# Softmax over the edges of a graph: steps of 16 channels, a PSUM input in every VectorE operation of the loop, and maxima stored for one late gather

## The chip, the cores and the metric

The kernel runs on one core of one Trainium2 chip. The metric is device time in microseconds (us) of the whole launch; the median of three runs of the kernel before is 4719.56 us.

## What is computed

Two layers of a graph network run on 6250 nodes with 64 channels and 206250 edges, sorted by their destination. Only the second layer's core concerns this change: a softmax over the edges of each destination node, per channel.

```python
def _L1_gnn_ref(features, W_lin, b_lin, W_out, b_out, src, dst):
    ef = jnp.concatenate([features[src], features[dst]], axis=-1)
    att = jax.nn.relu(ef @ W_lin.T + b_lin)
    mx = jax.ops.segment_max(att, dst, num_segments=n_nodes)
    ex = jnp.exp(att - mx[dst])
    den = jax.ops.segment_sum(ex, dst, num_segments=n_nodes)
    alpha = ex / den[dst]
    new_features = jax.ops.segment_sum(alpha * ef, dst, num_segments=n_nodes)
    return new_features @ W_out.T + b_out
```

The logit of an edge is A[src] + B[dst], where A and B are rows of one product per node; the kernel makes those tables once and gathers rows of them.

## The kernel before

The kernel has five phases, each a block that all engines leave together: `setup_phase`, `sum_phase` (the first layer), `node_phase` (the tables of the second layer), `softmax_phase` and `end_phase`. The change is in `softmax_phase`, with three small tables of indices that are written in `setup_phase`.

The edges, padded to 206336, lie as 128 partitions of T = 1612 edges each, in order of destination. The softmax phase walks along them in CHUNKS2 = 52 chunks of K2 = 31 edges a partition. Tiles of a chunk are laid out as channel by edge, with one column in front of each channel's 31 (K1 = 32): that column takes the carry from the chunk before, so that one scan over 64 x 32 columns runs along all channels. `m.same` is 1 where an edge has the destination of the edge before it, and 0 where a new node begins. A scan multiplies its running value by the mask before it adds (or takes the maximum with) the next element, so it restarts at each new node.

Per chunk:

- **GpSimd (POOL)** issues 31 indirect gathers (line 927), one per edge column: each fetches, for 128 edges, a row of 128 numbers (A and the node features) of the table `tab2` into `ah_src`, of which there are two. Ahead of a chunk's gathers it waits until VectorE has used the buffer two chunks before (`q_ready`).
- **SyncE** loads `vin`, the rows of `v` that hold B at each node's first edge and zeros elsewhere, and stores the finished sums (`rows2`) to HBM.
- **ScalarE** spreads `m.same` over the 64 channels into `mask2` (line 936), turns `vin` into `b_run` (941), makes the weights in three activations (945, 947, 949), and turns the sums into rows (955, 956).
- **TensorE** adds B and the gathered A into the logits `zb_ps` by two matmuls with the identity for each of four blocks of 16 channels (1137, 1138), once the whole chunk has been gathered and VectorE has done with the old logits.
- **VectorE** waits for the logits of all 64 channels, puts the carry of the maximum in front (1022), scans for the running maximum `mx` (1025), writes the step of the maximum (1029) and the argument of the weight (1030); spreads B of the next chunk over its edges by four scans (1016); keeps the maximum of the partition's first node (`first_max`, 1035 to 1040); multiplies the weights with the gathered rows (1047), masks the steps (1055), and scans the sums `den` and `num` (1062, 1066).

A partition's first node may have begun in the partition before. So behind the loop the last values of each partition are turned, scanned over the partitions and turned back, and combined with the first node's own maximum `m.seg_m` (1112 to 1117). Then the end phase gathers the sums of each node (line 1189, 49 gathers).

VectorE's `pair` sets the order of its work by hand; the first two and last two chunks are written out and the others run as a hardware loop:

```python
attention(k, q)
if not (last and q == 1):
    spread_b(k + 1, 1 - q, False)
    first_max(k)
weighted(k, q)
scale_step(k)
sums(k, first and q == 0)
```

Of the operands of VectorE's large operations, `wt` and `zb` are PSUM; `mask`, `b_run`, `mx`, `pw`, `qs`, `fm`, `den`, `num`, `m.first` and the gathered `ah_src` are SBUF.

## Time and profile before

| | us |
|---|---|
| median of three runs (4717.26 to 4724.69) | 4719.56 |
| the profiled execution | 4715.51 |
| its span | 4713.7 |
| POOL busy | 3565.5 |
| VectorE busy | 3147.7 |
| TensorE busy | 2073.8 |
| ScalarE busy | 1812.0 |
| the softmax loop's gathers, first to last | 2200 |

The span runs from the first to the last instruction of the profiled execution. The phases differ in what limits them, so each is read by itself: a group of instructions by line shows how long one takes and what the engine waited for ahead of it, and the timeline shows what ran beside it. POOL's busy time counts the issue of a gather, not its landing; the time between two gathers is listed as idle, released by "issue" where the profile shows nothing that it waited for.

### The profile page before, as it was taken

The numbers are of one execution on the slowest core, as the hardware profiler recorded it, in microseconds if no ns is written. First come the engines' busy times: TensorE is split into PE (matmuls) and PEld (weight loads), VectorE is DVE, ScalarE is ACT, GpSimd is POOL, SyncE is SP. The second block draws the span as 40 slices with busy tenths as digits, with TensorE's granted clock in tenths as the row PEclk, the third lists the DMA queues.
The fourth block names the chain that finished last, engine by engine and source line by source line (L and its number), as shares of the span: only waits on it lengthen the run. The fifth ranks groups of instructions, "written<-read, shape, count | busy, mean of one in ns | idle before, by whom it ended". The sixth has DMA issues, their size and how long they took to land. (4 is left out here: it accounts for less than half of the span.)

```text
span 4713.7 us, 26727 instructions
## 1 busy us (share of the span) xinstructions
PE 2073.8 (44%) x6449; PEld 974.3 (21%) x6449; DVE 3147.7 (67%) x3501; ACT 1812.0 (38%) x1469; POOL 3565.5 (76%) x3380
## 2 busy tenths in 40 slices
PE   3767765555555655555612222222222222223325
PEld 1333322222222322223600000000000000000004
DVE  5766655555555655546438777877778777877777
ACT  2333333333333333333224434444343444444432
POOL 5777777777777777776777777777777777777764
PEclk8887877777777777777556666566666666566666
DMA  5445454544444544543123333333333333333322
GB/s 177 140 140 155 134 153 148 144 143 148 140 147 148 145 142 148 147 141 109 53 68 125 126 127 107 118 125 126 121 105 125 126 126 109 116 125 126 126 89 72
DMA packets 176008, 599.97 MB, mean 127 GB/s; under 512 B 70224, under 2 KB 70604, under 8 KB 157407
## 3 DMA queue, kind: packets, MB, share of 16 engines
q1 hardware_dynamic: 67313, 433.45, 27.3%
q0 software_dynamic: 107904, 165.16, 14.0%
q10 hardware_dynamic: 750, 0.93, 0.1%
q8 instruction: 12, 0.20, 0.0%
q14 instruction: 29, 0.24, 0.0%
HBM read 379.96 MB, written 219.34 MB: 127 GB/s over the span
## 5 line engine op out<-in xcount | busy, mean ns | idle before, releaser
L392 POOL DMA_INDIRECT h_src<-h_tab,idx x1612 | 1704.0, 1057 | 519.7 <-issue 483.6
L927 POOL DMA_INDIRECT ah_src<-tab,sources x1612 | 1709.1, 1060 | 491.1 <-issue 491.1
L1137 PE MATMUL zb_ps<-b_run,ident 128*128 128x496 f32 x416 | 290.2, 788 | 1600.1 <-DMA ah_src<-tab,sources 1600.1
L427 PE MATMUL hw<-w,spef 128*128 128x128 f32 x3224 | 556.9, 324 | 569.8 <-DVE msg L603 569.1
L479 ACT ACTIVATE lg<-zc 64x512 f32<-64x512 f32 x434 | 260.0, 599 | 1103.8 <-DVE zc L577 1093.6
L413 PE MATMUL z<-rbf,w1h 128*64 128x512 f32 x868 | 539.0, 709 | 323.5 <-DVE spef L586 247.5
L427 PEld LDWEIGHTS hw<-w,spef 128*128 128x128 f32 x3224 | 473.6, 225 | 989.1 <-issue 658.6
L600 DVE TENSOR_TENSOR msg<-h_src,hw 128x256 f32<-128x256 f32 x434 | 235.9, 544 | 614.9 <-DMA h_src<-h_tab,idx 611.7
L955 ACT COPY rows<-den 128x1984 f32<-128x1984 f32 x52 | 197.9, 3805 | 815.6 <-DVE num L1066 815.6
L577 DVE TENSOR_SCALAR zc<-z,b1h 64x512 f32<-64x512 f32 x434 | 305.6, 704 | 285.4 <-PE z L413 277.7
L1137 PEld LDWEIGHTS zb_ps<-b_run,ident 128*128 128x128 f32 x416 | 101.1, 258 | 1864.3 <-issue 1058.7
L1138 PE MATMUL zb_ps<-ah_src,ident 128*128 128x496 f32 x416 | 381.5, 1007 | 0.0
L1022 DVE COPY zb_ps<-mx 128x64 f32<-128x64 f32 x52 | 13.9, 267 | 488.0 <-PE zb_ps L1138 488.0
L493 ACT COPY rows<-run 128x1664 f32<-128x1664 f32 x62 | 213.5, 3444 | 262.1 <-DVE run L613 262.1
L586 DVE SCALAR_TENSOR_TENSOR spef<-z,b1h,lg 64x512 f32<-64x512 f32 x434 | 301.8, 695 | 6.3 <-ACT lg L481 6.1
L945 ACT ACTIVATE wt_ps<-wt_ps 128x1984 f32<-128x1984 f32 x52 | 94.0, 1808 | 463.0 <-DVE wt_ps L1029 463.0
L481 ACT ACTIVATE lg<-lg 64x512 f32<-64x512 f32 x434 | 260.1, 599 | 13.7
L1016 DVE TENSOR_TENSOR_SCAN b_run<-mask,b_run 128x512 f32<-128x512 f32 x208 | 238.4, 1207 | 3.1 <-issue 1.3
L613 DVE TENSOR_TENSOR_SCAN run<-mask,msg 128x1728 f32<-128x1728 f32 x62 | 233.1, 3759 | 4.6
L1062 DVE TENSOR_TENSOR_SCAN den<-wt_ps,pw 128x2048 f32<-128x2048 f32 x52 | 230.0, 4423 | 4.7
L1025 DVE TENSOR_TENSOR_SCAN mx<-mask,zb_ps 128x2048 f32<-128x2048 f32 x52 | 229.8, 4420 | 1.8
L1066 DVE TENSOR_TENSOR_SCAN num<-wt_ps,qs 128x2048 f32<-128x2048 f32 x52 | 228.7, 4397 | 0.0
(211 smaller groups left out, 3117.6 us busy)
## 6 DMA issues: line engine op xcount, KB each, us to landing
rbf<-in_rbf_t SPq DMA_DIRECT2D x62, 1664.0 KB
s<-rows SPq DMA_DIRECT2D x52, 1984.0 KB, 7.8
spef<-in_ef_t SPq DMA_DIRECT2D x62, 832.0 KB, 7.0
v<-zeros SPq DMA_DIRECT2D x62, 832.0 KB
s<-rows SPq DMA_DIRECT2D x62, 832.0 KB, 3.5
vin<-v SPq DMA_DIRECT2D x52, 992.0 KB, 10.4
h_src<-h_tab,idx POOLq DMA_INDIRECT x1612, 2.4
ah_src<-tab,sources POOLq DMA_INDIRECT x1612
```

Source lines behind the costliest of these rows:

```text
L392: nc.gpsimd.indirect_dma_start(g[q][:, t, :], None, d.h1_tab, bass.IndirectOffsetOnAxis(idx[q][:, t:t + 1], 0)).then_inc(arrived, 16)
L413: nc.tensor.matmul(z[j % 2][:, 0:n], m.w1h[:, :], rbf[q][:, col:col + n], start=True, stop=True).then_inc(s.z_ready, 1)
L427: nc.tensor.matmul(out[:, t, :], spef[q][:, col:col + P], m.w23[:, :], start=(t == 0), stop=False, skip_group_check=True)
L479: nc.scalar.activation(lg[j % 2][:, 0:n], zc[j % 2][:, 0:n], ACT.Exp).then_inc(s.exp_ready, 1)
L481: nc.scalar.activation(lg[j % 2][:, 0:n], lg[j % 2][:, 0:n], ACT.Ln, bias=1.0).then_inc(s.log_ready, 1)
L577: nc.vector.tensor_scalar(zc[j % 2][:, 0:n], z[j % 2][:, 0:n], m.b1h[:, 0:1], 14.0, ALU.add, ALU.min).then_inc(s.z_clamped, 1)
L586: nc.vector.scalar_tensor_tensor(spef[q][0:C, col:col + n], z[j % 2][:, 0:n], m.b1h[:, 0:1], lg[j % 2][:, 0:n], ALU.add, ALU.max).then_inc ...
L600: nc.vector.tensor_tensor(out, g[q][:, t0:t1, :].rearrange("p t c -> p c t"), hw[j % 2][:, 0:t1 - t0, 0:C].rearrange("p t c -> p c t"), AL ...
L927: nc.gpsimd.indirect_dma_start(g[k % 2][:, t, :], None, d.tab2, bass.IndirectOffsetOnAxis(m.sources[:, k * K2 + t:k * K2 + t + 1], 0)).the ...
L1016: nc.vector.tensor_tensor_scan(flat(b_run[q][:, part, :]), flat(mask[q][:, part, :]), flat(b_run[q][:, part, :]), 0.0, ALU.mult, ALU.add). ...
L1137: nc.tensor.matmul(zb[:, part, 1:], m.ident[:, :], b_run[q][:, part, 1:], start=True, stop=False)
L1138: last = nc.tensor.matmul(zb[:, part, 1:], m.ident[:, :], g[q][:, :, part].rearrange("p t c -> p c t"), start=False, stop=True)
```

## The change

The loop's unit of work becomes a step of 16 channels: the logits, the weights and the sums of a chunk are made in four steps, and each engine's program is written out for all 52 chunks. In every large VectorE operation of the loop one input now lies in PSUM: the weights `pw`, the products `qs`, and a second copy of the mask (`mask_ps`, 16 channels wide, the same for all four steps) move there, `wt` moves to SBUF. `mx`, `den` and `num` become pairs of buffers, the gathers have three (G2). The carry of the maximum comes in by a small matmul, the carry of `den` by a copy on ScalarE. `first_max` goes: SyncE stores each chunk's `mx` to HBM (`maxima`), VectorE finds ahead of the loop in which chunk and column the partition's first node ends, and behind the loop one gather fetches that chunk's 64 x 32 maxima, of which the column is picked (a product with a one-hot row and a maximum).

```diff
-        g = [sb(f"ah_src{q}", [P, K2, 2 * C]) for q in range(2)]
+        g = [sb(f"ah_src{r}", [P, K2, 2 * C]) for r in range(G2)]
...
+        wt = [sb(f"wt{r}", [P, CB, K1]) for r in range(2)]
+        mask = [sb(f"mask2_{q}", [P, CB, K1]) for q in range(2)]
+        bank = lambda name: pb(name, [P, BANK])[:, :].rearrange("p (c t) -> p c t", t=K1)
+        mask_ps = [bank(f"mask_ps{q}") for q in range(2)]
+        zb = [bank(f"zb_ps{r}") for r in range(2)]
+        pw = [bank(f"pw_ps{r}") for r in range(2)]
+        qs = bank("qs_ps")
...
+            def store_max(k):
+                sp.wait_ge(s.mx_ready, BLOCKS * (k + 1))
+                sp.dma_start(max_rows[:, k, :], flat(mx[k % 2])).then_inc(s.mx_stored[k % 2], 16)
...
             for k in range(CHUNKS2):
                 if k + 2 < CHUNKS2:
                     load_b(k + 2)
-                store(k)
+                if k:
+                    store_sums(k - 1)
+                store_max(k)
...
+            pool.wait_ge(s.first_found, 1)
+            pool.wait_ge(s.q_ready, BLOCKS * (CHUNKS2 - 1))
+            for q in range(2):
+                pool.wait_ge(s.mx_stored[q], 16 * CHUNKS2 // 2)
+            nc.gpsimd.indirect_dma_start(first_row, None, d.maxima,
+                                         bass.IndirectOffsetOnAxis(first_i[:, 0:1], 0)).then_inc(s.first_row_in, 16)
...
+            for k in range(CHUNKS2):
+                if k + 1 < CHUNKS2:
+                    spread_mask(k + 1)
+                weights(k, 0)
+                if k:
+                    sums_to_rows(k - 1, den, slice(0, C), s.den_copied)
+                weights(k, 1)
+                if k:
+                    num_to_rows(k - 1)
+                weights(k, 2)
+                weights(k, 3)
+                if k + 2 < CHUNKS2:
+                    turn_b(k + 2)
...
+                nc.vector.tensor_tensor_scan(run, flat(mask_ps[k % 2]), run, 0.0, ALU.mult, ALU.add).then_inc(s.b_ready, 1)
...
+                nc.vector.tensor_tensor_scan(flat(own), flat(mask[k % 2]), flat(logit), 0.0, ALU.mult, ALU.max).then_inc(s.mx_ready, 1)
...
+                nc.vector.tensor_tensor(step[:, :, 1:], step[:, :, 1:], mask_ps[k % 2][:, :, 1:], ALU.mult).then_inc(s.w_ready, 1)
...
+                nc.vector.tensor_tensor(qs[:, :, 1:], share[:, :, 1:],
+                                        g[k % G2][:, :, C + c.start:C + c.stop].rearrange("p t c -> p c t"), ALU.mult).then_inc(s.q_ready, 1)
...
+            for k in range(CHUNKS2):
+                if k + 1 < CHUNKS2:
+                    carry_b(k + 1)
+                for b in range(BLOCKS):
+                    attention(k, b)
+                    if k + 1 < CHUNKS2:
+                        fill_b(k + 1, b)
+                    if b:
+                        sums(k, b - 1)
+                sums(k, BLOCKS - 1)
...
+            dve.wait_ge(s.first_row_in, 16)
+            ch.then_wait(nc.vector.tensor_tensor(picked[:, :, :], first_row.rearrange("p (c t) -> p c t", t=K1),
+                                                 first_one[:, :].unsqueeze(1).to_broadcast([P, C, K1]), ALU.mult))
+            ch.then_wait(nc.vector.tensor_reduce(m.seg_m[:, :], picked[:, :, :], AX.X, ALU.max))
...
+                nc.tensor.matmul(out[:, :, 1:], m.ident[:, :], b_run[k % 2][:, c, 1:], start=True, stop=False, skip_group_check=True)
+                nc.tensor.matmul(out[:, :, 0:1], m.ident[:, :], mx[1 - k % 2][:, c, K2:K1], start=False, stop=False, skip_group_check=True)
+                pe.wait_ge(s.gather2_in[k % G2], 16 * K2 * (k // G2 + 1))
+                nc.tensor.matmul(out[:, :, 1:], m.ident[:, :], g[k % G2][:, :, c].rearrange("p t c -> p c t"),
+                                 start=False, stop=True, skip_group_check=True).then_inc(s.z2_ready, 1)
```

On VectorE, the body of the softmax loop, one chunk from the step of its maximum to its first sum, before (`ah_src` are the gathered rows, `fm` belongs to `first_max`; a scan is printed as SCALAR_TENSOR_TENSOR):

```order
L1029 TENSOR_TENSOR wt_ps<-zb_ps,mx 128x64x31
L1030 SCALAR_TENSOR_TENSOR pw<-zb_ps,mx 128x64x31
L1013 COPY b_run<-b_run 128x64
L1016 SCALAR_TENSOR_TENSOR b_run<-mask_1,b_run 128x512 x4
L1035 TENSOR_TENSOR fm<-mx,first 128x992 x2
L1038 TENSOR_REDUCE fm_max<-fm 128x64
L1040 TENSOR_TENSOR seg_m<-seg_m,fm_max 128x64
L1047 TENSOR_TENSOR qs<-pw,ah_src 128x16x31 x4
L1049 COPY pw<-den 128x64
L1050 COPY qs<-num 128x64
L1055 TENSOR_TENSOR wt_ps<-wt_ps,same 128x64x31
L1062 SCALAR_TENSOR_TENSOR den<-wt_ps,pw 128x2048
```

The same place now, the second step of a chunk with the sums of the step ahead of it:

```order
L1078 SCALAR_TENSOR_TENSOR mx<-mask_1,zb_ps 128x512
L1081 TENSOR_TENSOR wt<-zb_ps,mx 128x16x31
L1082 SCALAR_TENSOR_TENSOR pw_ps<-zb_ps,mx 128x16x31
L1071 SCALAR_TENSOR_TENSOR b_run<-mask_ps,b_run 128x512
L1087 TENSOR_TENSOR wt<-wt,mask_ps 128x16x31
L1090 TENSOR_TENSOR qs_ps<-pw_ps,ah_src 128x16x31
L1092 COPY qs_ps<-num 128x16
L1096 SCALAR_TENSOR_TENSOR den<-wt,pw_ps 128x512
L1099 SCALAR_TENSOR_TENSOR num<-wt,qs_ps 128x512
```

The scans are cut in four, the sums of a step stand one step behind its maximum, the rows of `fm` are gone, and the operations that read two SBUF tiles (1016, 1035, 1047) have become 1071 and 1090 with a tile whose name ends in `_ps`, in PSUM.

On ScalarE, the body of the loop in a chunk before:

```order
L945 ACTIVATE wt_ps<-wt_ps 128x64x31
L947 ACTIVATE pw<-pw 128x64x31
L949 ACTIVATE wt_ps<-wt_ps 128x64x31
L936 COPY mask_1<-same 128x64x31
L941 COPY b_run<-vin 128x64x31
L955 COPY rows<-den 128x31x64
L956 COPY rows<-num 128x31x64
```

And now, the first two steps of a chunk (the other two have the same rows of 978 to 985, and `b_run` behind them):

```order
L964 COPY mask_ps<-same 128x16x31
L965 COPY mask_0<-same 128x16x31
L978 ACTIVATE wt<-wt 128x16x31
L980 ACTIVATE pw_ps<-pw_ps 128x16x31
L983 COPY pw_ps<-den 128x16
L985 ACTIVATE wt<-wt 128x16x31
L991 COPY rows<-den 128x31x64
L978 ACTIVATE wt<-wt 128x16x31
L980 ACTIVATE pw_ps<-pw_ps 128x16x31
L983 COPY pw_ps<-den 128x16
L985 ACTIVATE wt<-wt 128x16x31
L991 COPY rows<-num 128x31x64
```

The copies of the sums to rows now belong to the chunk before, and stand ahead of the activations of the second and the third step.

## Rows read from the trace of the kernel before

**Rows 1.** The page: busy time by engine, and GB/s in 40 slices.
```profile
PE 2073.8 (44%) x6449; PEld 974.3 (21%) x6449; DVE 3147.7 (67%) x3501; ACT 1812.0 (38%) x1469; POOL 3565.5 (76%) x3380
...
GB/s 177 140 140 155 134 153 148 144 143 148 140 147 148 145 142 148 147 141 109 53 68 125 126 127 107 118 125 126 121 105 125 126 126 109 116 125 126 126 89 72
```

**Rows 2.** Groups by line: busy us, mean ns | idle us before, what ended it.
```profile
L927 POOL DMA_INDIRECT ah_src<-tab,sources x1612 | 1709.1, 1060 | 491.1 <-issue 491.1
L392 POOL DMA_INDIRECT h_src<-h_tab,idx x1612 | 1704.0, 1057 | 519.7 <-issue 483.6 <-DMA idx<-in_src 28.9 <-DVE msg L603 7.3
...
L1137 PE MATMUL zb_ps<-b_run,ident 128*128 128x496 f32 x416 | 290.2, 788 | 1600.1 <-DMA ah_src<-tab,sources 1600.1
...
L1016 DVE TENSOR_TENSOR_SCAN b_run<-mask,b_run 128x512 f32<-128x512 f32 x208 | 238.4, 1207 | 3.1 <-issue 1.3
...
L955 ACT COPY rows<-den 128x1984 f32<-128x1984 f32 x52 | 197.9, 3805 | 815.6 <-DVE num L1066 815.6
...
L1047 DVE TENSOR_TENSOR qs<-pw,ah_src 128x496 f32<-128x496 f32 x208 | 194.8, 996 | 3.7 <-ACT pw L947 1.9
...
L1035 DVE TENSOR_TENSOR fm<-mx,first 128x992 f32<-128x992 f32 x104 | 117.8, 1172 | 0.2 <-DVE tail L1088 0.2
L1029 DVE TENSOR_TENSOR wt_ps<-zb_ps,mx 128x1984 f32<-128x1984 f32 x52 | 116.1, 2232 | 1.8
...
L945 ACT ACTIVATE wt_ps<-wt_ps 128x1984 f32<-128x1984 f32 x52 | 94.0, 1808 | 463.0 <-DVE wt_ps L1029 463.0
...
L1022 DVE COPY zb_ps<-mx 128x64 f32<-128x64 f32 x52 | 13.9, 267 | 488.0 <-PE zb_ps L1138 488.0
```

**Rows 3.** Stretches: length, busy us (instructions) of PE, PEld, DVE, ACT, POOL; clock, DMA, GB/s.
```profile
2396.00:2425.00 29.00, 0.00 (x0) 0.00 (x0) 0.00 (x0) 1.64 (x1) 21.91 (x24) 0.50 0.30 87
3029.50:3071.40 41.90, 11.87 (x16) 3.92 (x16) 33.32 (x22) 18.30 (x7) 32.45 (x32) 0.63 0.35 111
```

**Rows 4.** Timeline of one chunk: start, length in us, engine, line, operation.
```profile
3029.81 4.42 DVE L1025 TENSOR_TENSOR_SCAN mx<-mask,zb_ps 128x2048 f32<-128x2048 f32 x1
...
3033.68 0.94 POOL L927 DMA_INDIRECT ah_src<-tab,sources  x1 [0.30 <-issue]
...
3038.54 0.22 DVE L1013 COPY b_run<-b_run 128x64 f32<-128x64 f32 x1
...
3038.79 4.63 DVE L1016 TENSOR_TENSOR_SCAN b_run<-mask,b_run 128x512 f32<-128x512 f32 x4
...
3041.18 1.88 POOL L927 DMA_INDIRECT ah_src<-tab,sources  x1 [0.30 <-issue]
...
3043.34 2.26 DVE L1035 TENSOR_TENSOR fm<-mx,first 128x992 f32<-128x992 f32 x2
3043.36 1.96 POOL L927 DMA_INDIRECT ah_src<-tab,sources  x1 [0.31 <-issue]
...
3048.15 3.75 DVE L1047 TENSOR_TENSOR qs<-pw,ah_src 128x496 f32<-128x496 f32 x4
...
3051.20 1.52 POOL L927 DMA_INDIRECT ah_src<-tab,sources  x1 [0.30 <-issue]
```

**Rows 5.** Timeline: the first and the last gather of the softmax loop.
```profile
2381.99 3.29 POOL L927 DMA_INDIRECT ah_src<-tab,sources  x1 [0.30 <-issue]
...
4581.03 0.94 POOL L927 DMA_INDIRECT ah_src<-tab,sources  x1 [0.30 <-issue]
```

**Rows 6.** Timeline from the last gather's landing to the end phase.
```profile
4583.63 1.99 PE L1137 MATMUL zb_ps<-b_run,ident 128*128 128x496 f32 x2 [31.09 <-DMA ah_src<-tab,sources]
...
4594.86 0.27 DVE L1022 COPY zb_ps<-mx 128x64 f32<-128x64 f32 x1 [8.72 <-PE zb_ps L1138]
...
4616.46 4.40 DVE L1066 TENSOR_TENSOR_SCAN num<-wt_ps,qs 128x2048 f32<-128x2048 f32 x1
...
4624.44 3.59 ACT L956 COPY rows<-num 128x1984 f32<-128x1984 f32 x1
...
4635.20 0.94 POOL L1189 DMA_INDIRECT agg<-s,last_i  x1 [53.22 <-POOLq L861]
```

More of the change, by code:

```diff
@@ L51 @@
 CHUNKS2 = T // K2
+G2 = 3
 BLOCKS = 4
@@ L930, in _, with spread_mask @@
+            pool.wait_ge(s.first_found, 1)
+            pool.wait_ge(s.q_ready, BLOCKS * (CHUNKS2 - 1))
+            for q in range(2):
+                pool.wait_ge(s.mx_stored[q], 16 * CHUNKS2 // 2)
+            nc.gpsimd.indirect_dma_start(first_row, None, d.maxima,
+                                         bass.IndirectOffsetOnAxis(first_i[:, 0:1], 0)).then_inc(s.first_row_in, 16)
         @block.scalar
         def _(act):
-            def spread(k, q, first):
-                if not first:
-                    act.wait_ge(s.mx_ready, k - 1)
-                nc.scalar.copy(mask[q][:, :, 1:], over_channels(m.same[:, bass.ds(k * K2, K2)])).then_inc(s.mask2_ready, 1)
+            def spread_mask(k):
+                if k >= 2:
+                    act.wait_ge(s.w_ready, BLOCKS * (k - 1))
+                same = over_channels(m.same[:, k * K2:(k + 1) * K2], CB)
+                nc.scalar.copy(mask_ps[k % 2][:, :, 1:], same).then_inc(s.mask2_ready, 1)
+                nc.scalar.copy(mask[k % 2][:, :, 1:], same).then_inc(s.mask2_ready, 1)
@@ L959, in to_rows @@
                 act.sem_inc(s.rows2_ready, 1)
-            def pair(i, first, last):
-                for q in range(2):
-                    k = i * 2 + q
-                    weights(k)
-                    if not last:
-                        spread(k + 2, q, False)
-                    to_rows(k, first and q == 0)
-            act.wait_ge(s.mask2_zero, 2)
-            spread(0, 0, True)
-            spread(1, 1, True)
-            pair(0, True, False)
-            with act.Fori(1, LASTP) as i:
-                pair(i, False, False)
-            pair(LASTP, False, True)
+            act.wait_ge(s.mask2_zero, 4)
+            act.wait_ge(s.carries_zero, 1)
+            spread_mask(0)
+            turn_b(0)
+            turn_b(1)
+            for k in range(CHUNKS2):
+                if k + 1 < CHUNKS2:
+                    spread_mask(k + 1)
+                weights(k, 0)
+                if k:
+                    sums_to_rows(k - 1, den, slice(0, C), s.den_copied)
+                weights(k, 1)
+                if k:
+                    num_to_rows(k - 1)
[3 more added lines that the diff above has]
+                    turn_b(k + 2)
+            sums_to_rows(CHUNKS2 - 1, den, slice(0, C), s.den_copied)
+            num_to_rows(CHUNKS2 - 1)
             def exp_of(ap, n):
@@ L1001, in _ @@
             dve.sem_inc(s.open_h2t_ready, 1)
+            dve.wait_ge(s.bo_in, 16)
+            ch.step(nc.vector.tensor_tensor(m.x[:, :, :], m.x[:, :, :], m.bo[:, :].unsqueeze(1).to_broadcast([P, NB, C]), ALU.add))
             dve.wait_ge(s.b_open_ready, 1)
             nc.vector.tensor_copy(b_run[0][:, :, 0:1], open_ps[:, P:P + C].unsqueeze(2)).then_inc(s.b_carry, 1)
[L1004 to L1017 removed]
@@ L1043, in weighted @@
-            def weighted(k, q):
-                dve.wait_ge(s.pw_ready, k + 1)
-                for part in blocks:
-                    nc.vector.tensor_tensor(qs[:, part, 1:], pw[:, part, 1:],
-                                            g[q][:, :, C + part.start:C + part.stop].rearrange("p t c -> p c t"), ALU.mult).then_inc(s.q_ready, 1)
-                nc.vector.tensor_copy(pw[:, :, 0:1], den[:, :, K2:K1]).then_inc(s.d_carry, 1)
-                nc.vector.tensor_copy(qs[:, :, 0:1], num[:, :, K2:K1]).then_inc(s.n_carry, 1)
@@ L1070, in pair @@
-            def pair(i, first, last):
-                for q in range(2):
-                    k = i * 2 + q
-                    attention(k, q)
-                    if not (last and q == 1):
-                        spread_b(k + 1, 1 - q, False)
-                        first_max(k)
-                    weighted(k, q)
-                    scale_step(k)
-                    sums(k, first and q == 0)
-            spread_b(0, 0, True)
-            pair(0, True, False)
-            with dve.Fori(1, LASTP) as i:
-                pair(i, False, False)
@@ L1085, in _ @@
-            pair(LASTP, False, True)
-            for r, part in enumerate((mx, den, num)):
+            ch.then_wait(nc.vector.tensor_reduce(first_n[:, :], m.first[:, :], AX.X, ALU.add))
+            ch.then_wait(nc.vector.tensor_scalar(ends_at[:, :], m.chunk_end_i[:, :], first_n[:, 0:1], None, ALU.is_lt))
+            ch.then_wait(nc.vector.tensor_reduce(first_chunk[:, :], ends_at[:, :], AX.X, ALU.add))
+            ch.step(nc.vector.tensor_tensor(first_i[:, :], first_chunk[:, :], m.max_base_i[:, :], ALU.add))
@@ new lines, in _ @@
+            for b in range(BLOCKS):
+                fill_b(0, b)
+            for k in range(CHUNKS2):
+                if k + 1 < CHUNKS2:
+                    carry_b(k + 1)
+                for b in range(BLOCKS):
+                    attention(k, b)
[4 more added lines that the diff above has]
+                sums(k, BLOCKS - 1)
+            last = (CHUNKS2 - 1) % 2
+            for r, part in enumerate((mx[last], den[last], num[last])):
```

211 lines of the change are left out of this document (105 added, 106 removed).

## The prediction

> **What bounds the kernel now.** I read first the page's busy times, then the groups by line, then the timeline of two chunks of the softmax loop, then its ends. GpSimd (POOL) is the busiest engine, 3565.5 of 4713.7 us [rows 1]. The softmax loop issues 1612 indirect gathers from it (52 chunks of 31), and their group has only one kind of idle time in front of it, "issue", 491.1 us or 0.305 us each: POOL waits for no other engine there [rows 2]. From the first gather at 2381.99 us to the end of the last at 4581.97 us the loop lasts 2200 us [rows 5], and 1709.1 + 491.1 = 2200.2 us [rows 2]: the issue of gathers, back to back, is the loop. The others follow it. TensorE waits 1600.1 us ahead of its first matmul of each chunk, for the gathers to land, and VectorE waits 488.0 us ahead of the first copy of each chunk, for TensorE: 9.4 us a chunk [rows 2]. So VectorE has that much to spare, and what it saves by itself is worth nothing; only what makes a gather shorter, and what lies in front of or behind the loop, changes the time.
>
> A gather takes 0.94 us and the next begins 0.30 us later; so it is where VectorE is idle (24 gathers in the 29 us from 2396 us on [rows 3]) and under most of its instructions. But the mean is 1.060 us [rows 2], because some are long: in one chunk 1.88 us under the four scans of line 1016, 1.96 us under line 1035, 1.52 us under line 1047 [rows 4]. I took all 1612 apart: 1375 take under 1.0 us (mean 0.942) and 237 more (mean 1.73). Each of the 237 overlaps line 1016 (124), 1047 (102), 1035 alone (10) or, once at the start, 997. Those four have two inputs in SBUF, and no output in PSUM. Under the instructions of which one input is in PSUM (lines 1025, 1029, 1030, 1055, 1062, 1066) no gather is long, as the one at 3033.68 us under line 1025 shows [rows 4], nor is one that has only the one-input reduction of line 1038 over it. The surplus is 237 x (1.732 - 0.942) = 187 us, some 3.6 us a chunk.
>
> **The change, part by part.**
>
> *The port of the gathers.* The scan that spreads B now takes its mask from PSUM, the product with the gathered rows takes the weights from PSUM, and line 1035 is gone. All that made gathers long in the loop therefore becomes a form under which they take 0.94 us. What stays: the addition of the output bias (line 997), which made the first gather 3.29 us long [rows 5], 2.3 us; and one copy of 64 columns a chunk from SBUF to SBUF (line 1013 before). Of the gathers that this copy overlaps (44) all take under 1.0 us, so it costs 0. Ahead of the loop come six small operations that find the late row, two of them with two inputs in SBUF; if each held a gather for 1 us or so, and 997 one more, it would be some 5 us, and I take 0. Sum: 187 - 2.3 = 185 us gained, between 180 and 185. The floor of the loop is then 1612 x (0.942 + 0.305) = 2010 us, or 38.7 us a chunk where there were 42.3.
>
> *Does VectorE keep up with 38.7 us?* A scan of 512 columns takes 1.207 us [rows 2]; from 992 columns in 1.172 us and 1984 in 2.232 us comes 0.11 us + 1.07 ns a column, so 0.64 us for 496; the product with the gathered rows, which reads with a stride, is kept at 0.996 us [rows 2]. One step of 16 channels has four scans, three operations of 496, one such product and one copy of at most 0.22 us: 4.83 + 1.92 + 1.00 + 0.22 = 7.97 us, four steps 31.9 us, with the copy of B's carry 32.1 us. In a chunk of before VectorE is busy 33.3 of 41.9 us with 22 instructions [rows 3]; now there are 37. If each of them cost 0.1 us more than its row, it is 35.8 us, still under 38.7. So splitting the work in four (15 more fixed costs) is hidden by the gathers, with 3 to 7 us to spare a chunk; beyond that every microsecond a chunk is 52 us.
>
> *ScalarE.* Three activations of 496 columns (1.808 us for 1984 [rows 2], so some 0.6 us each with the fixed part) and one copy per step, two masks, and the three long copies (twice some 3.8 us, as line 955 [rows 2], and one of about that size) come to some 21 us of 38.7. The new wait is that the second and third steps' activations stand behind a copy to rows of 3.8 us in ScalarE's queue, and VectorE's `sums` of that step behind them. But between `attention` of such a step and its `sums` VectorE has two scans of B (2.4), the `sums` of the step before (0.64 + 1.0 + 0.22 + 2.4) and the next step's `attention` (1.2 + 0.64 + 0.64), 9.2 us of its own work, against 3.8 + 2.1 us on ScalarE: covered. Without that cover it would be up to 3.8 us, twice a chunk.
>
> *TensorE, DMA, code.* TensorE gets a matmul of 16 columns a step beside the two of 496 and is busy 11.9 of 41.9 us now [rows 3]: hidden. The carry of the maximum, copied by VectorE before, goes with it. The stored maxima are 54.5 MB more on SyncE's queue; some 126 GB/s in the loop become about 126 x 2200 / 2015 + 54.5 MB / 2015 us = 165 GB/s, and the first slice of the run moves 177 GB/s [rows 1], so I count nothing. On SyncE the store stands behind the sums of the chunk before and ahead of the load of `v` two chunks on; that load has a whole chunk to spare. VectorE, ScalarE and TensorE now run straight code in place of loops; POOL's 1612 gathers are straight code already and no gap between them is over 0.32 us: nothing. A third buffer for gathers removes a wait that never showed. Three more iotas at the start lie under the load of x.
>
> *The end.* Today 53.2 us pass from the last gather to the first of the end phase [rows 6]. In it VectorE starts 12.9 us after the last gather, since TensorE makes the logits of all 64 channels first [rows 6]. Now one matmul behind the gather does for the first step: 1.7 us to land and (4594.86 - 4583.63) / 8 = 1.4 us for the matmul [rows 6], so VectorE starts 9 to 10 us sooner. Then four steps without scans of B (4 x 6.8 us) against 26.0 us today [rows 6]: sums done some 31 us after the last gather, against 38.9 us. The copies to rows (7.1 us) and the store behind them (7.2 us) [rows 6] follow as before: 45.5 us, 7.7 us gained. Beside that runs the late gather of the maxima and its product and reduction (2 x 2.2 us), where line 1035 and its reduction stood: some 44 us, about level, if the gather lands by 38 us. A gather of 8 KB a row isn't in the trace. Between one at 0.94 us, and one sixteen times as long (its rows are sixteen times as long as the loop's), the end is from 8 us shorter to 2 us longer; with VectorE quicker than my rows, 12 us shorter. I take 7.5, since gathers of 256 bytes a row (line 392) and of 512 (line 927) have the same mean, 1.06 us [rows 2].
>
> **Sum.** The profiled execution took 4715.5 us (span 4713.7). 4715.5 - 185 - 7.5 = 4523 us. The median of the runs shown is 4 us above it, so 4527 us. By the bounds: 4719.6 - 185 - 12 = 4523 to 4719.6 - 180 + 2 = 4542.
>
> **Rivals.**
>
> *A: part of the delay stays.* The product of the weights with the gathered rows still reads those with a stride, and writes PSUM. If it were the stride of the read and not the second SBUF input that delayed the gathers under line 1047, some 100 of them would stay 0.59 us longer: +60 us, 4587 us. For it: line 1047 delays less than 1016 and 1035. Against: those two read without a stride and delay more.
>
> *B: the copies do it.* Here the rows come first: the gather under line 1035, an elementwise product, is 1.96 us long [rows 4]. If it were not the operations with two inputs but the 64-column copies beside them, the delays around line 1013 would stay, some 115 us: 4642 us. Against: a copy of 0.22 us can't hold a gather that begins 2.6 us later, as at 3041.18 us [rows 4], and the gathers under that copy are short. The Trainium skill, page "SBUF — State Buffer", section "Who interferes with whom", says that `tensor_copy` was seen to stall DMAs issued from GpSimd and `tensor_tensor` not. This trace disagrees, by the 1.96 us just named; by that sentence case B would hold. The same section lets an instruction with two SBUF inputs contend with GpSimd's reads of SBUF, which is what the row looks like.
>
> *C: ScalarE or the many small steps become the bound.* If VectorE waits, by itself or for ScalarE, so that a chunk takes 40.5 us, it is 52 x 1.8 = 94 us more, 4621 us. If it waited behind all three long copies of ScalarE in each chunk (3 x 3.7 us), 32.1 + 11.2 = 43.3 us a chunk, the loop would take 2252 us, 52 more than before, and the kernel about 4764 us (4719.6 + 52 - 7.5): **slower**. This decides from 10.2 us of waits a chunk on. For it: ScalarE's answer is now asked for four times a chunk. Against: the cover worked out above, and ScalarE is idle nearly half the time.
>
> **How the numbers follow.** Forecast 0.76; A 0.08; B 0.03; C at about 4621 us 0.08, C slower 0.04; the rest, a loss elsewhere that eats the gain, 0.01. The range has to hold 8 in 10: the forecast's own bounds, widened by 8 us below for what VectorE's rows may hide, and up to A: 4515 to 4590. A measurement of this kernel can tell about 0.2%, 9 us, from no change; faster by more than that is all but C slower and the rest: 0.94, the same 0.02, slower 0.04.
>
> **What would show it.** Right: the group of 1612 gathers has a mean near 0.945 us and idle of 0.305 us each, with "issue" alone ahead of it; VectorE keeps a wait for TensorE of some 5 us or more once a chunk; some 46 us from the last gather to the end phase. Wrong in the first term: gathers of 1.5 us or more still standing under the product or the scans. Wrong in the cover: idle time ahead of POOL's gathers that VectorE releases, or VectorE waiting for ScalarE's activations. Wrong at the end: VectorE waiting for the row of the maxima.

## The result and the profile after

The changed kernel takes 4524.15 us (median of 4 runs, 4521.41 to 4527.1) against 4718.41 us for the kernel before in the same comparison: a ratio of 0.9593, 95% interval 0.9581 to 0.9605. The forecast was 4527 us. The profiled execution took 4524.53 us, its span is 4522.7 us.

The page's busy time by engine, for the line in [rows 1]:

```profile
PE 2184.5 (48%) x6865; PEld 1054.9 (23%) x6865; DVE 2978.2 (66%) x4291; ACT 1840.6 (41%) x2197; POOL 3381.3 (75%) x3384
...
GB/s 183 138 138 149 141 154 145 142 148 145 147 144 143 147 145 152 138 146 149 78 53 118 156 155 151 160 162 161 162 161 161 162 154 160 156 157 153 153 138 98
```

POOL lost 184 us of busy time, which is nearly all of the 191 us between the two profiled executions. The groups by line answer to [rows 2] (L948 was L927, L1171 with L1168 was L1137 with L1138, L1078 took the place of L1022 as the operation that waits for the logits, L1090 was L1047; columns as there):

```profile
L396 POOL DMA_INDIRECT h_src<-h_tab,idx x1612 | 1703.9, 1057 | 519.4 <-issue 484.3 <-DMA idx<-in_src 28.4 <-DVE msg L607 6.7
L948 POOL DMA_INDIRECT ah_src<-tab,sources x1612 | 1523.3, 945 | 491.2 <-issue 491.2
...
L1171 PE MATMUL zb_ps<-ah_src,ident 128*128 128x496 f32 x416 | 403.7, 1061 | 1078.0 <-DMA ah_src<-tab,sources 1078.0
...
L1078 DVE TENSOR_TENSOR_SCAN mx<-mask,zb_ps 128x512 f32<-128x512 f32 x208 | 253.6, 1219 | 468.1 <-PE zb_ps L1171 452.6 <-issue 8.9
...
L1090 DVE TENSOR_TENSOR qs_ps<-pw_ps,ah_src 128x496 f32<-128x496 f32 x208 | 204.9, 985 | 0.0
```

The 1612 gathers of the softmax loop now take 0.945 us each where they took 1.060. The idle time in front of them is what it was, 0.305 us each, and nothing but "issue" ends it: POOL is still the bound. Of all 1612, one is long (3.1 us, under the addition of the output bias, at the start). VectorE waits 468.1 us ahead of its first operation of a chunk, 9.0 us a chunk, and of these 452.6 us are ended by TensorE's logits.

The timeline of one chunk, for [rows 4]:

```profile
3009.00 1.22 DVE L1071 TENSOR_TENSOR_SCAN b_run<-mask_ps,b_run 128x512 f32<-128x512 f32 x1
...
3009.43 0.94 POOL L948 DMA_INDIRECT ah_src<-tab,sources  x1 [0.30 <-issue]
...
3014.22 0.98 DVE L1090 TENSOR_TENSOR qs_ps<-pw_ps,ah_src 128x496 f32<-128x496 f32 x1
...
3014.43 0.94 POOL L948 DMA_INDIRECT ah_src<-tab,sources  x1 [0.30 <-issue]
```

A gather that begins 0.4 us into the scan of B, or 0.2 us into the product, is as short as any other. And the end of the loop, for [rows 6], from the last gather to the first of the end phase:

```profile
4395.12 0.94 POOL L948 DMA_INDIRECT ah_src<-tab,sources  x1 [0.30 <-issue]
...
4399.76 1.22 DVE L1078 TENSOR_TENSOR_SCAN mx<-mask,zb_ps 128x512 f32<-128x512 f32 x1 [8.91 <-issue]
...
4422.01 0.94 POOL L954 DMA_INDIRECT ah_src<-maxima,first_i  x1 [25.95 <-DMA maxima<-mx]
...
4425.20 1.20 DVE L1099 TENSOR_TENSOR_SCAN num<-wt,qs_ps 128x512 f32<-128x512 f32 x1
...
4429.92 3.55 ACT L991 COPY rows<-num 128x1984 f32<-128x1984 f32 x1
...
4433.58 0.31 ACT L1022 ACTIVATE w_old<-w_old 64x128 f32<-64x128 f32 x1
...
4434.12 0.28 DVE L1130 TENSOR_TENSOR w_old<-w_old,tl 64x128 f32<-64x128 f32 x1 [3.59 <-ACT w_new L1022]
...
4442.60 0.29 DVE L1149 TENSOR_TENSOR fix<-carry,e_car 128x128 f32<-128x128 f32 x1 [0.33 <-ACT e_car L1022]
...
4443.81 0.94 POOL L1219 DMA_INDIRECT agg<-s,last_i  x1 [20.86 <-POOLq L865]
```

The loop's gathers run from 2381.84 to 4396.06 us, 2014.2 us where it was 2200.0: 185.8 us less. The end takes 47.75 us where it took 53.2: 5.5 us less. Together 191.3 us, and the profiled executions differ by 191.0.

### The profile page after: what moved, and what is told of

Its sections match the earlier page's. It is cut to its first block and busy times, and to the rows that moved or that the text cites. A ratio compares the mean times of both kernels' runs of the same rounds, so it can differ in the third digit from the quotient of the medians.

```text
span 4522.7 us, 29511 instructions
## 1 busy us (share of the span) xinstructions
PE 2184.5 (48%) x6865; PEld 1054.9 (23%) x6865; DVE 2978.2 (66%) x4291; ACT 1840.6 (41%) x2197; POOL 3381.3 (75%) x3384
## 5 line engine op out<-in xcount | busy, mean ns | idle before, releaser
L948 POOL DMA_INDIRECT ah_src<-tab,sources x1612 | 1523.3, 945 | 491.2 <-issue 491.2
L1171 PE MATMUL zb_ps<-ah_src,ident 128*128 128x496 f32 x416 | 403.7, 1061 | 1078.0 <-DMA ah_src<-tab,sources 1078.0
L1078 DVE TENSOR_TENSOR_SCAN mx<-mask,zb_ps 128x512 f32<-128x512 f32 x208 | 253.6, 1219 | 468.1 <-PE zb_ps L1171 452.6
L978 ACT ACTIVATE wt<-wt 128x496 f32<-128x496 f32 x208 | 128.8, 619 | 1015.2 <-DVE wt L1081 1015.1
L1168 PE MATMUL zb_ps<-b_run,ident 128*128 128x496 f32 x416 | 305.9, 828 | 240.8 <-DVE pw_ps L1082 233.5
L1171 PEld LDWEIGHTS zb_ps<-ah_src,ident 128*128 128x128 f32 x416 | 81.6, 245 | 1083.6 <-DMA ah_src<-tab,sources 1083.6
L1071 DVE TENSOR_TENSOR_SCAN b_run<-mask_ps,b_run 128x512 f32<-128x512 f32 x208 | 252.0, 1213 | 0.2 <-DVE first_one L1056 0.2
L1096 DVE TENSOR_TENSOR_SCAN den<-wt,pw_ps 128x512 f32<-128x512 f32 x208 | 251.7, 1210 | 0.0
L1099 DVE TENSOR_TENSOR_SCAN num<-wt,qs_ps 128x512 f32<-128x512 f32 x208 | 248.6, 1195 | 0.0
L1168 PEld LDWEIGHTS zb_ps<-b_run,ident 128*128 128x128 f32 x416 | 98.7, 262 | 514.7 <-issue 514.6
L1090 DVE TENSOR_TENSOR qs_ps<-pw_ps,ah_src 128x496 f32<-128x496 f32 x208 | 204.9, 985 | 0.0
```

Source lines behind the costliest of these rows:

```text
L948: nc.gpsimd.indirect_dma_start(g[k % G2][:, t, :], None, d.tab2, bass.IndirectOffsetOnAxis(m.sources[:, k * K2 + t:k * K2 + t + 1], 0)).th ...
L1071: nc.vector.tensor_tensor_scan(run, flat(mask_ps[k % 2]), run, 0.0, ALU.mult, ALU.add).then_inc(s.b_ready, 1)
L1078: nc.vector.tensor_tensor_scan(flat(own), flat(mask[k % 2]), flat(logit), 0.0, ALU.mult, ALU.max).then_inc(s.mx_ready, 1)
L1168: nc.tensor.matmul(out[:, :, 1:], m.ident[:, :], b_run[k % 2][:, c, 1:], start=True, stop=False, skip_group_check=True)
L1171: nc.tensor.matmul(out[:, :, 1:], m.ident[:, :], g[k % G2][:, :, c].rearrange("p t c -> p c t"), start=False, stop=True, skip_group_check= ...
```

## The experiments

All times are medians; differences are against the changed kernel's 4524 us, or against the kernel before that ran with them.

**Is it the second SBUF input?** The scan of B with its mask from SBUF again:

```diff
-                nc.vector.tensor_tensor_scan(run, flat(mask_ps[k % 2]), run, 0.0, ALU.mult, ALU.add).then_inc(s.b_ready, 1)
+                nc.vector.tensor_tensor_scan(run, flat(mask[k % 2]), run, 0.0, ALU.mult, ALU.add).then_inc(s.b_ready, 1)
```

> The changed kernel, but the scan that spreads B takes its mask from the SBUF copy again, so it has two SBUF inputs; sizes, order and everything else stay. Theory (two SBUF inputs delay a gather): gathers of 1.5 to 2 us come back under line 1071 and only there. Under the four adjacent scans of before they cost 114 us in all; now the four stand apart, so 80 to 190 us more, about 4635 us. Rival (the 64-column copies beside the scans did it): nothing changes, 4524 us and a mean gather of 0.945 us. Rival (it was the smaller steps and the straight order, not the operand's place): nothing changes either.

Measured: 4551.85 us, 28 us more. The group of the gathers in this kernel:

```profile
L948 POOL DMA_INDIRECT ah_src<-tab,sources x1612 | 1555.2, 965 | 491.3 <-issue 491.3
```

53 long gathers came back under line 1071 and nowhere else in the loop; 51 under the first scan of each chunk and two under the four scans ahead of the loop. All but one of these two begin 0.37 to 0.53 us into a scan. Nothing but the place of one operand was changed, so the 64-column copy (still there) and the smaller steps (still there) fall as causes. But the size that was expected, 80 to 190 us, is three times too large: only one scan of four holds a gather. The first and the second scan of a chunk:

```profile
3015.36 1.22 DVE L1071 TENSOR_TENSOR_SCAN b_run<-mask,b_run 128x512 f32<-128x512 f32 x1
...
3015.79 1.53 POOL L948 DMA_INDIRECT ah_src<-tab,sources  x1 [0.30 <-issue]
...
3018.88 0.95 POOL L948 DMA_INDIRECT ah_src<-tab,sources  x1 [0.30 <-issue]
3019.08 1.21 DVE L1071 TENSOR_TENSOR_SCAN b_run<-mask,b_run 128x512 f32<-128x512 f32 x1
...
3020.13 0.94 POOL L948 DMA_INDIRECT ah_src<-tab,sources  x1 [0.30 <-issue]
```

At a chunk's second, third and fourth scan one gather begins with the scan or up to 0.22 us ahead of it, and the next 1.03 us or more into it; all of these take 0.94 to 0.95 us. The held gathers show why the later one is free: each ends 0.75 us after a scan (0.747 to 0.755 in all 53), so a gather of 0.94 us grows only when more than some 0.2 us of the scan are left at its start.

The product, with `pw` and `qs` in SBUF and `wt` in PSUM as in the kernel before:

```diff
-        wt = [sb(f"wt{r}", [P, CB, K1]) for r in range(2)]
...
-        pw = [bank(f"pw_ps{r}") for r in range(2)]
-        qs = bank("qs_ps")
+        wt = [bank(f"wt_ps{r}") for r in range(2)]
+        pw = [sb(f"pw{r}", [P, CB, K1]) for r in range(2)]
+        qs = sb("qs", [P, CB, K1])
...
-                nc.vector.tensor_tensor(step[:, :, 1:], step[:, :, 1:], mask_ps[k % 2][:, :, 1:], ALU.mult).then_inc(s.w_ready, 1)
+                nc.vector.tensor_tensor(step[:, :, 1:], step[:, :, 1:], mask[k % 2][:, :, 1:], ALU.mult).then_inc(s.w_ready, 1)
```

> The changed kernel, but the weights pw and the products qs lie in SBUF and wt in PSUM, as before, so that only the product of the weights with the gathered rows has two SBUF inputs. Theory: the product delays gathers by some 0.6 us again; 60 us in all before, 50 to 110 now that the four products stand apart: about 4590 us. Rival A (the stride with which the gathered rows are read delays gathers, whatever the other operand): the stride is the same, so no difference, 4524 us.

Measured: 4550.72 us, 27 us more, with 52 long gathers, all under line 1090. The stride of the gathered rows is the same in both kernels, so rival A falls too; the changed kernel, which reads with that stride and has no such long gather, says the same. Here the output `qs` moved together with `pw`, so of the product this run does not tell the two apart; for the scan `scan_mask_sbuf` does, as its output is `b_run` in SBUF either way. The held gathers end 0.83 us after their product. The size is again half of the lower end that was expected.

**Why so few?** The scans with two SBUF inputs as in `scan_mask_sbuf`, and the four of them put side by side, as they stood in the kernel before:

```diff
-                    if k + 1 < CHUNKS2:
-                        fill_b(k + 1, b)
+                    if k + 1 < CHUNKS2 and b == 0:
+                        for part in range(BLOCKS):
+                            fill_b(k + 1, part)
```

> As scan_mask_sbuf (the scans of B with two SBUF inputs), with the four scans one behind the other after the first step's maximum, as they stood before, in place of one in each step. With the scans apart one gather a chunk was long, not two to three, and the cost 28 us. Theory (the chunk starts with a gather's landing, so VectorE's instructions meet the gathers, which come every 1.25 us, at the same phase in every chunk; short ones can slip between two, a stretch of 4.6 us can't): one or two gathers a chunk are long, 50 to 115 us over 4524, about 4600 us. Rival (each scan costs the same wherever it stands): 4552 us again.

Measured: 4601.05 us, 77 us more and 49 us above the version with the scans apart. Timeline of one chunk of it:

```profile
3032.68 4.56 DVE L1071 TENSOR_TENSOR_SCAN b_run<-mask,b_run 128x512 f32<-128x512 f32 x4
3033.19 1.46 POOL L948 DMA_INDIRECT ah_src<-tab,sources  x1 [0.30 <-issue]
...
3034.95 1.93 POOL L948 DMA_INDIRECT ah_src<-tab,sources  x1 [0.30 <-issue]
```

Two gathers a chunk are long (104 in all), with the instructions of `scan_mask_sbuf` in another order. The first begins 0.51 us into the first scan. The second begins some 1.1 us into the second scan, with less than 0.1 us of it left; but the third scan follows at once, and the gather ends 0.75 us after that one. So the price of an operation with two SBUF inputs hangs on where gathers, which come every 1.25 us, stand when it begins, and on what follows it. That phase is nearly the same in each of the chunks: in the changed kernel the first scan of the maximum begins 0.78 to 0.96 us after the start of a gather, in every chunk. This fits a chunk's work being started by a gather's landing.

**How much has VectorE to spare?** One, and three, further scans in each step (PSUM mask, output that nothing reads):

```diff
+        spare = [sb(f"spare{r}", [P, CB, K1]) for r in range(3)]
...
+                for out in spare:
+                    nc.vector.tensor_tensor_scan(flat(out), flat(mask_ps[k % 2]), flat(mx[k % 2][:, c, :]), 0.0, ALU.mult, ALU.max)
```

> The changed kernel with one more scan of 512 columns (mask in PSUM, maxima in SBUF, output to a spare tile that nothing reads) in each step's sums: 208 scans of 1.2 us, 250 us of VectorE work. Theory (POOL sets the time, VectorE has 8.7 us a chunk to spare): 4.6 to 4.8 us a chunk are covered, only the last chunk's 4 scans show: 4524 to 4532 us. Rival (VectorE's chain is close to the bound): 4560 us or more.

> The same with three such scans a step, 12 a chunk, 13.7 to 14.4 us. Theory: that is over the 8.7 us that VectorE has to spare, so VectorE becomes the bound: 52 x (13.7 - 8.7) to 52 x (14.4 - 8.7) and some 14 us at the end, 4800 to 4840 us, with idle time ahead of POOL's gathers that VectorE releases. Rival (the waits on ScalarE and TensorE stand inside VectorE's chain and its spare time is smaller than its idle time shows): more than 4860 us.

Measured: 4527.27 us with one, so 250 us of VectorE work cost 3 us. With three, 4770.33 us, 246 us more, 30 us under the range. The gathers, and VectorE's first operation of a chunk, with three:

```profile
L949 POOL DMA_INDIRECT ah_src<-tab,sources x1612 | 1524.2, 946 | 680.5 <-issue 478.5 <-DVE qs_ps L1093 202.0
...
L1079 DVE TENSOR_TENSOR_SCAN mx<-mask,zb_ps 128x512 f32<-128x512 f32 x208 | 252.0, 1212 | 32.7 <-PE zb_ps L1174 28.9 <-issue 0.2
```

POOL now waits 202.0 us for VectorE, and VectorE's own wait for the logits is gone: this is what the loop looks like when VectorE is the bound. 246 / 52 = 4.7 us a chunk is 12 scans of 1.14 us (start to start) less 9.0 us of idle time; the 14 us that were expected for the end did not come on top. Of the 9.0 us all but 0.6 were usable; no long wait is hidden in the chain, and rival C is nowhere near.

**The third buffer.**

```diff
-G2 = 3
+G2 = 2
```

> The changed kernel with two buffers for gathered rows in place of three. Theory (POOL never waited for a buffer): the last product of a chunk ends some 28 us after its gathers have landed and POOL comes back to that buffer 38.7 us after, so 4524 us within 0.2%. Rival (the third buffer carries part of the gain): idle time ahead of POOL's gathers that VectorE releases, and over 4535 us.

Measured: 4522.88 us, the same, and 491.3 us of "issue" alone in front of the gathers. It carries none of the gain.

**Do copies hold gathers?** A copy of 512 adjacent columns from SBUF to SBUF behind each step's sums:

```diff
+        spare = sb("spare", [P, CB * K1])
...
+                nc.vector.tensor_copy(spare[:, :], flat(num[k % 2][:, c, :]))
```

> The changed kernel with one more copy of 512 adjacent float32 columns from SBUF to SBUF (one input, spare output that nothing reads) behind each step's sums, 208 in all. Theory (only two SBUF inputs delay gathers): mean gather 0.945 us, the copies are covered, 4524 to 4530 us. Rival B in its general form (copies from SBUF to SBUF hold gathers): long gathers under the copy, one in four of the copies at least by some 0.5 us, 4545 us or more.

Measured: 4530.32 us, 6 us more. Both sides were partly wrong: 51 of the 208 copies do lengthen a gather, by 0.13 us in the mean.

```profile
3027.59 0.43 DVE L1102 COPY spare<-num 128x512 f32<-128x512 f32 x1
3027.76 1.07 POOL L949 DMA_INDIRECT ah_src<-tab,sources  x1 [0.31 <-issue]
```

The gather begins 0.17 us into the copy, when 0.26 us of it are left, and takes 1.07 us. So two SBUF inputs are not the only form; this copy with one does it as well. Such a gather ends 0.82 us after the copy, much as behind a scan or a product, so the copy is cheap because it is short: little of it is left where a gather begins. Even the 64-column copy of line 1013 in the kernel before shows it: four gathers that begin 0.04 to 0.05 us into it take 0.98 to 0.99 us, just under the 1.0 us by which the prediction sorted.

**Take `first_max` out of the kernel before, and nothing else** (the right weight of each partition's first node is left out with it):

```diff
-                        first_max(k)
...
-            first_max(CHUNKS2 - 1)
```

> The kernel before without the maximum of the partition's first node (lines 1035 to 1040 are left out, so the first node of each partition gets a wrong weight). It takes 4.8 us of VectorE's work from each chunk, 260 us in all. Theory: the time falls only by the delays that line 1035 made, 10 to 60 us, and some 5 us at the end: 4650 to 4705 us, with the gathers under lines 1016 and 1047 as long as before. Rival (VectorE's work itself counts): about 4460 us.

Measured: 4790.76 us, 72 us **slower** than the kernel before (ratio 1.0157, 1.0137 to 1.0178), with 241 us less for VectorE to do. Both theories fell. The group of its gathers, and a part of one chunk:

```profile
L927 POOL DMA_INDIRECT ah_src<-tab,sources x1612 | 1783.1, 1106 | 491.3 <-issue 491.3
```

```profile
3012.26 3.77 DVE L1047 TENSOR_TENSOR qs<-pw,ah_src 128x496 f32<-128x496 f32 x4
3012.29 4.84 POOL L927 DMA_INDIRECT ah_src<-tab,sources  x1 [0.30 <-issue]
3015.93 0.24 DVE L1049 COPY pw<-den 128x64 f32<-128x64 f32 x1
3016.06 0.24 DVE L1050 COPY qs<-num 128x64 f32<-128x64 f32 x1
```

A gather that begins 0.02 to 0.03 us behind the first product is held through all four products and both copies, 3.9 us, in 41 chunks; in nine others, with the same start, it is held through the first product only (1.78 to 1.81 us). In the kernel before the gather there began 0.03 us *ahead* of the product in 41 of 51 chunks, took 0.94 us, and the next two lost 0.6 us each. I tried two explanations. First, that the gap which the reduction of line 1038 left between the scans and the products had ended the hold; so only line 1035 and the update were taken out and the reduction was left (this and the next kernel, too, leave out the right weight of the first nodes):

```diff
-                for part in (slice(0, C // 2), slice(C // 2, C)):
-                    nc.vector.tensor_tensor(fm[:, part, :], mx[:, part, 1:], over_channels(m.first[:, bass.ds(k * K2, K2)], C // 2),
-                                            ALU.mult).then_inc(s.first_masked, 1)
...
-                nc.vector.tensor_reduce(fm_max[:, :], fm[:, :, :], AX.X, ALU.max).then_inc(s.first_reduced, 1)
...
+                nc.vector.tensor_reduce(fm_max[:, :], mx[:, :, 1:], AX.X, ALU.max)
```

> The kernel before, with the first-node maximum reduced to its one-input reduction (line 1038, now over the maxima themselves): line 1035 and the update of seg_m are left out, so the first node of each partition gets a wrong weight. It keeps 2.2 us of one-input work between the scans of B and the product. Theory (without that work the run of two-input operations from the scans through the product has no gap, and a gather that is caught at its second half is held to its end, 3.9 us; a one-input operation between them ends the hold): no gather near 4.8 us, the surplus of long gathers 110 to 190 us a run as in the kernel before or less, 4640 to 4715 us. Rival (leaving out line 1035 by itself made it slower, whatever stands in its place): 4780 us or more.

Measured: 4785.19 us. That explanation fell: here the gather begins 0.27 to 0.42 us behind the first product and takes 4.4 to 4.6 us, in 49 of 51 chunks. Second, the phase: `before_no_first_max` with two memsets that move the products 0.2 us back:

```diff
+                        for r in range(2):
+                            nc.vector.memset(fm[:, 2 * r:2 * r + 2, :], 0.0)
```

> before_no_first_max with two memsets of 62 columns (0.1 us each, into a tile that nothing reads) between the scans of B and the product, so that the product starts some 0.2 us later. The first-node maximum stays left out. In before_no_first_max a gather began 0.02 to 0.03 us behind the start of the first product in nearly every chunk and was held for 4.8 us, to the end of all four products and two copies; in the kernel before it began 0.03 us ahead of it, was free, and the next two were held 0.6 us each. Theory (phase decides): the gather now begins some 0.2 us ahead of the product, is free, and the next two cost some 1.3 us in place of 3.9: 52 x 2.6 = 135 us less than before_no_first_max, 4640 to 4700 us, with more work. Rival (the neighbourhood of scans and products, not the phase, makes the long hold): 4790 us or more.

Measured: 4657.28 us (ratio to the kernel before 0.9871, 0.9855 to 0.9888). Two memsets that do nothing took 133 us off. The gather now begins 0.12 us ahead of the product in most chunks and is free. The opposite test, the kernel before without the 0.23 us update of line 1040 (so the first nodes' maximum is not kept):

```diff
-                nc.vector.tensor_tensor(m.seg_m[:, :], m.seg_m[:, :], fm_max[:, :], ALU.max).then_inc(s.first_kept, 1)
-                dve.wait_ge(s.first_kept, k + 1)
```

> The kernel before without the one small operation that updates seg_m in the loop (line 1040, 0.23 us; the first node of each partition gets a wrong weight). Nothing else is touched. Theory (phase decides): the product starts some 0.25 us earlier, so the gather that began 0.03 us ahead of it begins 0.2 us behind it and is held to the end of the products, 3.7 us in place of 1.2 us a chunk: 80 to 140 us slower than the kernel before, 4800 to 4860 us, with less work. Rival (a small operation off the bound costs nothing): 4718 us within 0.2%.

Measured: 4721.11 us, ratio 1.001 (1.0 to 1.0019): no change that can be told, where 4800 to 4860 was expected. The gather did move behind the product's start, as the theory had it, but it was held for one product, not for four:

```profile
3000.58 3.75 DVE L1045 TENSOR_TENSOR qs<-pw,ah_src 128x496 f32<-128x496 f32 x4
3000.80 1.61 POOL L927 DMA_INDIRECT ah_src<-tab,sources  x1 [0.30 <-issue]
```

So the phase decides whether a gather is held: in the traces of the softmax loops that have such operations, every gather that begins 0.04 us or more behind the start of one, with 0.2 us or more of it left, is long. Between 0.02 and 0.04 us behind the start some are held and some are not. What decides for how long, one operation or the whole run of them, stays open. In three of these kernels a gather begins within the first 0.42 us of the products: it is mostly held long in `before_no_first_max` and `before_reduce_only`, and short in `before_no_update`, where VectorE waits for the reduction's semaphore right ahead of the products. Whether that wait keeps the hold short was not tried. It is not needed for a short one: nine chunks of `before_no_first_max` and two of `before_reduce_only` have one without it, and so do the gathers that begin under the second product in `before_shifted`.

**The same placing in the first layer.** The changed kernel's first loop shows one gather a chunk under a scan of 1728 columns with both inputs in SBUF; the 61 of them take 3.3 to 4.5 us and end 0.75 us after that scan, as in the softmax loop:

```profile
1503.81 3.76 DVE L617 TENSOR_TENSOR_SCAN run<-mask,msg 128x1728 f32<-128x1728 f32 x1
...
1504.03 4.29 POOL L396 DMA_INDIRECT h_src<-h_tab,idx  x1 [0.31 <-issue]
```

A mask for 8 channels goes to PSUM (both buffers in one bank, which `carry_ps` frees by moving in with `turned`), and the scan is done in eight pieces:

```diff
-        mask = [sb(f"mask1_{q}", [P, C, K + 1]) for q in range(2)]
+        CS = 8
+        mask_bank = pb("mask1_ps", [P, BANK])
+        SPAN = CS * (K + 1)
+        mask = [mask_bank[:, q * SPAN:(q + 1) * SPAN].rearrange("p (c t) -> p c t", t=K + 1) for q in range(2)]
...
-                    nc.vector.tensor_tensor_scan(flat(run[:, :, :]), flat(mask[q][:, :, :]), flat(msg[:, :, :]), 0.0,
-                                                 ALU.mult, ALU.add).then_inc(s.scan1_ready, 1)
+                    for c in range(0, C, CS):
+                        part = nc.vector.tensor_tensor_scan(flat(run[:, c:c + CS, :]), flat(mask[q]), flat(msg[:, c:c + CS, :]), 0.0,
+                                                            ALU.mult, ALU.add)
+                    part.then_inc(s.scan1_ready, 1)
```

> The changed kernel, and the same placing in the first layer's loop: its scan of the messages (line 617, 1728 columns, mask and messages both in SBUF) is done in eight pieces of 8 channels with a mask of 8 channels in PSUM. There 61 of 1612 gathers are 3.7 to 4.3 us long, each under that scan, 176 us more than 0.94 us each. Theory: they become short and POOL stays the bound of that loop: 4524 - 175 = about 4350 us. Rival (in that loop VectorE, ScalarE and TensorE can't follow POOL any faster): the gathers become short but idle time appears ahead of them, released by VectorE, and the time is 4440 us or more. Rival (not the operand's place): 4524 us or, by eight fixed costs a chunk, a little more.

Measured: 4353.08 us (4350.96 to 4354.46), a ratio to the kernel before of 0.9234 (0.9218 to 0.9249): 171 us under the changed kernel.

```profile
L399 POOL DMA_INDIRECT h_src<-h_tab,idx x1612 | 1529.1, 949 | 519.0 <-issue 484.9 <-DMA idx<-in_src 28.0 <-DVE msg L610 6.1
...
L621 DVE TENSOR_TENSOR_SCAN run<-mask_ps,msg 128x216 f32<-128x216 f32 x496 | 253.7, 584 | 4.6
```

The mean gather fell from 1.057 to 0.949 us with unchanged idle time, though the eight pieces take VectorE 4.1 us where one scan took 3.76. The pieces and the mask's place changed together here; that the place alone does it is shown by `scan_mask_sbuf`, for the other loop. This version beats both kernels.

## Why the prediction was right, point by point, and what it had wrong

- *The bound.* The issue of gathers was the softmax loop, and still is. `extra_1` shows it directly: 250 us of VectorE work for 3 us.
- *The port term: 185 us predicted, 185.8 us measured.* Of the kernel's 237 long gathers the bias addition's alone is left. What these runs show is the place of the second input; that a port is shared stays the prediction's name for it. One figure in its working is slightly off: the mean of the 1375 short gathers is 0.944 us, as its own group of 1709.1 us gives it, and not 0.942. The floor of the loop is then 1612 x (0.944 + 0.305) = 2013 us and not 2010; 2014.2 was measured. What made the sum safe is that the change takes every operation under which a gather had been long out of the chunks. Of one such operation alone the cost can't be read off its row: `scan_mask_sbuf` and `weights_sbuf` gave 28 and 27 us, where line 1016's gathers had lost some 114 and line 1047's some 60.
- *What stays.* The bias addition still costs one gather 2.2 us (2.3 predicted), now a later one. The 64-column copy costs nothing here; that it costs nothing anywhere was read through a bound of 1.0 us, as said above. And "two inputs in SBUF" as the whole rule is too narrow: `extra_copy` has one input and holds gathers for 0.13 us.
- *VectorE's 32.1 us a chunk: 29.7 measured* (38.7 less 9.0 idle). The rows' lengths overlap where one operation follows the next (a scan of 1.21 us begins 1.12 to 1.14 us after the one ahead of it), and the sum counted them in full. It erred to the safe side.
- *ScalarE's cover* held: ahead of line 1087, the first operation that needs the activations, VectorE waits 1.8 us in all, and ahead of line 1090 not at all.
- *The DMAs* held: 151 to 162 GB/s in the loop's full slices, where 165 was worked out, and the load of `v` lands in 5.0 us in place of 10.4.
- *The end: 7.5 us predicted, 5.5 measured.* This step missed something. The sums were done 30.3 us after the last gather (31 predicted), the late gather of 8 KB a row took 0.94 us of POOL and was done in time, so the lower end of its bound was right. But VectorE's chain was put level with the store, at 44 us, and ended at 46.8 us: its two exponentials stand in ScalarE's queue behind the copy of `num` to rows, 3.59 us in the rows above. Before, `first_max` of the last chunk covered that wait. The change took the cover away, and I costed the copy on the store's path only.
- *The total.* From the profiled execution the sum gives 4523 us, and 4524.5 was measured: 0.8 us more was gained at the gathers, 2.0 us less at the end, and 0.3 us was lost elsewhere. The forecast of 4527 added 4 us because the median before lay that far above the profiled execution; after the change the two agree (4524.15 and 4524.53). This step missed by some 4 us, and by luck the sum erred by 1.5 us the other way.
- *The rivals.* A and C fell as shown. B fell in the form in which it was put. Line 1035 and line 1071 with two SBUF inputs hold gathers by 0.6 to 1.0 us, a copy of 512 columns by 0.13. The Trainium skill, page "SBUF — State Buffer", section "Who interferes with whom", reports a probe in which `tensor_copy` stalled DMAs issued from GpSimd and `tensor_tensor` did not; this case agrees on the first in kind (0.13 us) and, for indirect gathers, disagrees on the second (1.96 us under line 1035). By that sentence the gain would have been near nothing; it was 185.8 us.

## What to carry to other kernels

Where GpSimd issues gathers back to back, look at the spread of their lengths, not only at the mean, and at what VectorE does under the long ones; if it is operations with two SBUF inputs, put one input into PSUM, even at the price of cutting the operation into pieces. Do it for all such operations of the loop at once: one alone gives what its phase gives, which can be a loss (72 us in `before_no_first_max`, where line 1035 was taken off the loop and the others were left). And before an operation is taken off the loop or out of its tail, ask what waited unseen beneath it.

## What was not expected of the hardware

- Less work made the kernel slower, and more made it faster: without `first_max` 72 us slower with 241 us less VectorE work; two memsets of 0.1 us a chunk on top of that, 133 us faster. A gather that begins 0.03 us ahead of the first product takes 0.94 us; one that begins 0.02 to 0.03 us behind it takes 4.8 us in 41 chunks and 1.8 us in nine.
- A held gather ends at a fixed time after the operation that held it: 0.75 us after a scan, 0.83 us after a product, 0.82 us after the copy of 512 columns. So its length can be worked out from where it begins: 0.43 us into a scan of 1.22 us it is 0.79 + 0.75 = 1.54 us, and 1.53 was measured.
- The scans are not lengthened by the gathers in turn: 1.217 us in `scan_mask_sbuf`, 1.213 with the mask in PSUM. The copy of `extra_copy` is: 0.43 us as a rule, 0.62 to 0.66 us where it begins 0.53 to 0.58 us after the start of a gather.
- A gather costs POOL 0.94 us whether it fetches 256 bytes, 512 bytes or 8 KB a row.
